# A recurrent scan by chunks in a two-block network: first products from unscaled weights, the normalization's root on VectorE, dummy products between the averages, and the chunks' ends read in place

**Trace summary.** One profiled execution on the slowest core, in us unless ns is written; L12 is line 12 of the kernel. 1 busy time (PEld: TensorE's weight loads), 2 busy tenths in 40 slices (PEclk: granted clock), 3 DMA queues, 4 the chain that ended last, 5 costly groups with the idle time before them and its releaser, 6 DMA issues.

```text
span 351.5 us, 4445 instructions
## 1 busy us (share of the span) xinstructions
PE 239.9 (68%) x1465; PEld 176.2 (50%) x1465; DVE 246.1 (70%) x423; ACT 122.5 (35%) x224; POOL 98.0 (28%) x137
## 2 busy tenths in 40 slices
PE   1086983845088698960785987908566793989994
PEld 1074773523043598950664767908456791332321
DVE  4979467798857200049799662379999599999994
ACT  3243333235224355623342553652233132131210
POOL 4002463259300492000053662001446313020000
PEclk9999898769659699995698998976895555699999
DMA  7100000000000000000000000000002971098611
GB/s 233 31 1 1 0 2 0 1 3 0 0 0 0 3 0 0 2 3 0 0 2 0 2 0 0 2 1 0 2 1 60 208 179 34 14 206 205 175 62 60
DMA packets 6635, 13.08 MB, mean 37 GB/s; under 512 B 2774, under 2 KB 3030, under 8 KB 6614
## 3 DMA queue, kind: packets, MB, share of 16 engines
q1 hardware_dynamic: 6470, 12.81, 14.4%
q10 hardware_dynamic: 144, 0.01, 0.0%
HBM read 2.32 MB, written 2.10 MB: 13 GB/s over the span
## 4 chain that ended last, share of the span: by engine, by line
PE 44%; DVE 40%; issue 5%; ACT 4%; POOL 3%; DMA 1%; DVEq 0%; SPq 0%; POOLq 0%; ACTq 0%
DVE var L316 5%; DVE sums L308 5%; PE ps L514 5%; PE ps L1149 4%; PE ps L807 4%; PE ps L1129 4%; PE ps L803 4%; PE ps L1045 2%; DVE xn L503 2%; PE ps L1059 2%; PE ps L980 2%; PE ps L907 2%; DVE gated L1583 2%; PE ps L1141 2%; DVE sd L324 2%
## 5 line engine op out<-in xcount | busy, mean ns | idle before, releaser
L514 PE MATMUL ps<-ident,xn 128*128 128x128 f32 x176 | 38.1, 359 | 69.8 <-DVE xn L503 38.5
L514 PEld LDWEIGHTS ps<-ident,xn 128*128 128x128 f32 x176 | 27.1, 186 | 83.4 <-issue 45.6
L688 POOL TENSOR_TENSOR gated<-gated,mask_c x16 | 20.9, 1328 | 57.8 <-DVE gated L1583 57.8
L705 POOL TENSOR_TENSOR x<-x,sg 128x512 f32 x16 | 20.9, 1309 | 42.7 <-DVE sg L1613 41.2
L316 DVE TENSOR_REDUCE var<-squares 128x32 f32<-128x1024 f32 (+1 forms) x24 | 26.9, 1119 | 0.0
L523 ACT ACTIVATE xt<-ps 128x512 f32<-128x512 f32 (+1 forms) x24 | 12.6, 525 | 40.1 <-PE ps L514 40.1
L1129 PE MATMUL ps<-gated,pick 96*128 96x512 bf16 x64 | 21.3, 421 | 2.6 <-ACT gated L1355 1.2
L840 ACT ACTIVATE gated_t<-ps,bn 128x128 f32<-128x128 f32 x56 | 18.0, 366 | 13.0 <-PE ps L807 11.0
L1583 DVE TENSOR_TENSOR gated<-ps,sg 128x512 f32<-128x512 f32 (+1 forms) x16 | 16.2, 1040 | 8.0 <-ACT sg L1300 7.8
L312 ACT ACTIVATE squares<-x 128x1024 f32<-128x1024 f32 x16 | 16.7, 1053 | 13.3 <-DVE x L1568 6.3
L688 POOL TENSOR_TENSOR gated<-gated,mask_a x8 | 11.1, 1384 | 34.5 <-DVE gated L1442 34.4
(11 more groups left out here) (254 smaller groups left out, 554.2 us busy)
## 6 DMA issues: line engine op xcount, KB each, us to landing
out_gate<-gated SPq DMA_DIRECT2D x32, 128.0 KB, 2.3
x_copies<-gated SPq DMA_DIRECT2D x32, 128.0 KB, 2.3
x<-in_x_dram SPq DMA_DIRECT2D x4, 512.0 KB, 5.6
out_dram<-x SPq DMA_DIRECT2D x8, 256.0 KB, 2.2
e_full<-in_L_ffn_expert_b_dram SPq DMA_DIRECT2D x12, 1.0 KB
mask_a<-in_L_conv_mask_dram SPq DMA_DIRECT2D x1, 64.0 KB, 6.9
mask_c<-in_L_conv_mask_dram SPq DMA_DIRECT2D x1, 64.0 KB, 1.8
w_x<-in_L_ffn_expert_w_dram SPq DMA_DIRECT2D x1, 32.0 KB
```

The lines of the kernel that those rows point to most:

```text
L514: ins = pe.transpose(bank(s)[:, t * P:(t + 1) * P], xn[:, s, t, :], ident[:, :])
L688: pool.tensor_tensor(v, v, m.to_broadcast([P, chans, n]), ALU.mult).then_inc(pj.masked, 1)
L705: pool.tensor_tensor(v, v, sg[:, s, :], ALU.add).then_inc(pj.added, 1)
```

**Starting point.**

- median of 3 runs: 352.62 us (352.32 to 354.21)
- the profiled execution's own time: 353.25 us
- its span, first to last instruction: 351.5 us
- mean granted TensorE clock: 0.837
- busy: TensorE, VectorE, ScalarE, GpSimd: 68%, 70%, 35%, 28%
- chain that ended last, by engine: PE 44%, DVE 40%, issue 5%, ACT 4%, POOL 3%

**Computes.**

```python
def _L0_ffn_ref(x, W, V, gamma, beta):          # x: (1, 16384, 32)
    Wx = jnp.einsum('bti,hi->bth', x, W)
    flat = Wx.reshape(B * T, H)
    mean = jnp.mean(flat, axis=0)
    var = jnp.var(flat, axis=0)
    Wx = ((flat - mean) * jax.lax.rsqrt(var + BN_EPS) * gamma + beta).reshape(B, T, H)
    def step(yt, wx_t):
        yt = jax.nn.sigmoid(wx_t + yt @ V.T)
        return (yt, yt)
    _, ys = jax.lax.scan(step, y0, jnp.swapaxes(Wx, 0, 1))
```

**Patch.**

1. **First products.** The two products that open the first sweep (step 4, no state to add) are made from `w_bt` and `x_cm` as soon as VectorE has left bank 2, before the statistics are finished. The sigmoid of that step gets the scale `bn[:, 8:9]` as well as the bias.
2. **The root.** The square root on ScalarE and the inversion and correction behind it are replaced by the integer-and-two-corrections form that the layer norms use (`root_of`, cut out of `take_rstd`), all on VectorE.
3. **Dummy products.** `idle_products(n)` issues n products of 512 bfloat16 columns into bank 1, which nobody reads: 3 before the first average, 2 before the second, 6 before the product with the diagonal. The averages move to bank 7, the scaled weights to bank 6.
4. **Ends in place.** The second sweep reads the last states from `y_cm` and not from `ends`. The wrap is a product of 127 columns written one column further. Its two `w_bs` products stand ahead of the wait, which is now for the last states of both streams themselves. `ends` is still copied for the comparison; ScalarE waits for the copies only before it writes step 15.

```diff
@@ sweep_pe
-            if first:
+            begin = FIRST + 1 if first else 1
+            if not first:
+                last = y_cm[:, 2 * CHUNK - 1, :]
                 for st in range(2):
-                    pe.matmul(summed(st, FIRST, FIRST % 2), w_bs[:, :], x_cm[:, CHUNK * st + FIRST, :],
-                              start=True, stop=True, skip_group_check=True).then_inc(stepped[st], 1)
-                begin = FIRST + 1
-            else:
-                pe.matmul(summed(0, 0, 0), w_bs[:, :], x_cm[:, 0, :], start=True, stop=False,
-                          skip_group_check=True)
-                pe.matmul(summed(0, 0, 0), v_next[:, :], ends[:, 1:P + 1], start=False, stop=False,
-                          skip_group_check=True)
-                pe.matmul(summed(0, 0, 0), v_wrap[:, :], ends[:, 0:P], start=False, stop=True,
+                    pe.matmul(summed(st, 0, 0), w_bs[:, :], x_cm[:, CHUNK * st, :], start=True, stop=False,
+                              skip_group_check=True)
+                if begun:
+                    begun()
+                pe.matmul(summed(0, 0, 0), v_next[:, :], last, start=False, stop=False, skip_group_check=True)
+                pe.matmul(summed(0, 0, 0)[:, 1:P], v_wrap[:, :], last[:, 0:P - 1], start=False, stop=True,
                           skip_group_check=True).then_inc(stepped[0], 1)
...
-                pe.matmul(summed(1, 0, 0), v_t[:, :], ends[:, P + 1:2 * P + 1], start=False, stop=True,
+                pe.matmul(summed(1, 0, 0), v_t[:, :], y_cm[:, CHUNK - 1, :], start=False, stop=True,
                           skip_group_check=True).then_inc(stepped[1], 1)
@@ TensorE, behind groups(pe, turn_group(pe, p_b), wx)
+            def idle_products(n):
+                for _ in range(n):
+                    pe.matmul(bank(1).rearrange("p (k o) -> p k o", o=P), ones_h[:, :],
+                              ones_b[:, :].unsqueeze(1).to_broadcast([P, GROUP, P]), start=True, stop=True,
+                              skip_group_check=True)
+            pe.wait_ge(p_b.used, GROUPS - 1)
+            for st in range(2):
+                pe.matmul(bank(2 + 2 * st)[:, 0:P], w_bt[:, :], x_cm[:, CHUNK * st + FIRST, :], start=True,
+                          stop=True, skip_group_check=True).then_inc(s_step[st], 1)
+            idle_products(3)
             pe.wait_ge(bn_dve, 1)
-            pe.matmul(bank(4)[:, 0:1], avg4[:, :], mv[:, 0:1], start=True, stop=True).then_inc(bn_pe, 1)
+            pe.matmul(bank(7)[:, 0:1], avg4[:, :], mv[:, 0:1], start=True, stop=True).then_inc(bn_pe, 1)
+            idle_products(2)
             pe.wait_ge(bn_dve, 2)
...
+            idle_products(6)
             pe.wait_ge(bn_dve, 3)
...
+            def first_swept():
+                for st in range(2):
+                    pe.wait_ge(s_state[st], SWEPT)
             sweep_pe(pe, s_step, s_state, -FIRST, True)
-            pe.wait_ge(ends_kept, 1)
-            sweep_pe(pe, s_step, s_state, SWEPT)
+            sweep_pe(pe, s_step, s_state, SWEPT, begun=first_swept)
@@ ScalarE
-            act.wait_ge(bn_var, 1)
-            act.activation(bn[:, 4:5], bn[:, 3:4], ACT.Sqrt).then_inc(bn_act, 1)
             act.wait_ge(bn_done, 1)
-            sweep_act(act, s_step, s_state, -FIRST, FIRST)
-            act.wait_ge(ends_kept, 1)
-            sweep_act(act, s_step, s_state, SWEPT)
+            for st in range(2):
+                act.wait_ge(s_step[st], 1)
+                act.activation(y_cm[:, CHUNK * st + FIRST, :], bank(2 + 2 * st)[:, 0:P], ACT.Sigmoid,
+                               bias=bn[:, 9:10], scale=bn[:, 8:9]).then_inc(s_state[st], 1)
+            sweep_act(act, s_step, s_state, -FIRST, FIRST + 1)
+            sweep_act(act, s_step, s_state, SWEPT, kept=lambda: act.wait_ge(ends_kept, 1))
@@ VectorE
             dve.wait_ge(bn_pe, 2)
-            dve.tensor_scalar(bn[:, 3:4], bank(4)[:, 0:1], EPS_LN, None, ALU.add).then_inc(bn_var, 1)
-            dve.wait_ge(bn_act, 1)
-            chain(dve, dve.reciprocal(bn[:, 5:6], bn[:, 4:5]))
-            chain(dve, dve.tensor_tensor(bn[:, 6:7], bn[:, 5:6], bn[:, 5:6], ALU.mult))
...
-            chain(dve, dve.tensor_tensor(bn[:, 8:9], bn[:, 7:8], rep_w[:, 328:329], ALU.mult))
+            chain(dve, dve.tensor_scalar(bn[:, 3:4], bank(7)[:, 0:1], EPS_LN, None, ALU.add))
+            root_of(dve, bn[:, 3:4], bn[:, 4:5], bn[:, 5:6])
+            chain(dve, dve.scalar_tensor_tensor(bn[:, 4:5], bn[:, 5:6], 1.5 * CUBIC, bn[:, 4:5], ALU.add, ALU.mult))
+            chain(dve, dve.tensor_tensor(bn[:, 8:9], bn[:, 4:5], rep_w[:, 328:329], ALU.mult))
             dve.tensor_scalar(diag[:, :], ident[:, :], bn[:, 8:9], None, ALU.mult).then_inc(bn_dve, 1)
```

More of the change, by code:

```diff
@@ L97, in build @@
         y_cm = gated_t[:, 0:C, :]
-        ends = sb("ends", [P, 2 * P + 1])
+        ends = sb("ends", [P, 2 * P])
         xd = gated[:, 0:C, :]
@@ L325, in take_var, with root_of @@
             take_rstd(dve, nm, p)
-        def take_rstd(dve, nm, p):
-            v, y, t = piece(nm, sd, p), piece(nm, rstd, p), piece(nm, newton, p)
+        def root_of(dve, v, y, t):
             chain(dve, dve.tensor_scalar(y.bitcast(I32), v.bitcast(I32), -0.5, ROOT, ALU.mult, ALU.add))
@@ L336, in take_rstd @@
             chain(dve, dve.scalar_tensor_tensor(t, t, -0.5 * CUBIC ** 3, v, ALU.mult, ALU.mult))
+        def take_rstd(dve, nm, p):
+            v, y, t = piece(nm, sd, p), piece(nm, rstd, p), piece(nm, newton, p)
+            root_of(dve, v, y, t)
             dve.scalar_tensor_tensor(y, t, 1.5 * CUBIC, y, ALU.add, ALU.mult).then_inc(nm.done, 1)
@@ L792, in flat, with sweep_pe @@
             return t[:, bass.ds(J, 1), :].rearrange("p a i -> p (a i)") if not isinstance(J, int) else t[:, J, :]
-        def sweep_pe(pe, stepped, state, base, first=False):
+        def sweep_pe(pe, stepped, state, base, first=False, begun=None):
             def summed(st, k, b):
@@ L833, in sweep_pe, with sweep_act @@
                     step(body * it + begin + 3 + k, (begin + 3 + k) % 2)
-        def sweep_act(act, stepped, state, base, first=0):
+        def sweep_act(act, stepped, state, base, first=0, kept=None):
             for k in range(first, CHUNK):
+                if kept and k == CHUNK - 1:
+                    kept()
                 for st in range(2):
@@ L843, in keep_ends @@
         def keep_ends(dve, signal):
[L845 to L846 removed]
+            dve.tensor_copy(ends[:, 0:P], y_cm[:, 2 * CHUNK - 1, :])
+            dve.tensor_copy(ends[:, P:2 * P], y_cm[:, CHUNK - 1, :]).then_inc(signal, 1)
         @block.tensor
@@ L1405, in _ @@
             dve.memset(v_wrap[:, :], 0.0)
-            dve.memset(ends[:, :], 0.0)
             dve.memset(lhs_b[0:C, 4, :], 0.0)
@@ L1521, in _ @@
             dve.wait_ge(bn_pe, 1)
-            chain(dve, dve.tensor_copy(bn[:, 0:1], bank(4)[:, 0:1]))
+            chain(dve, dve.tensor_copy(bn[:, 0:1], bank(7)[:, 0:1]))
             chain(dve, dve.tensor_tensor(bn[:, 1:2], mv[:, 0:1], bn[:, 0:1], ALU.subtract))
@@ L1537, in _ @@
             dve.wait_ge(bn_pe, 3)
-            dve.tensor_copy(w_bs[:, :], bank(4)[:, 0:P]).then_inc(bn_dve, 1)
+            dve.tensor_copy(w_bs[:, :], bank(6)[:, 0:P]).then_inc(bn_dve, 1)
             for st in range(2):
@@ L1544, in _ @@
                 dve.wait_ge(s_state[st], SWEPT + CHUNK)
-            dve.tensor_tensor(dif[:, 0:P], y_cm[:, 2 * CHUNK - 1, :], ends[:, 1:P + 1], ALU.subtract)
-            chain(dve, dve.tensor_tensor(dif[:, P:2 * P], y_cm[:, CHUNK - 1, :], ends[:, P + 1:2 * P + 1],
+            dve.tensor_tensor(dif[:, 0:P], y_cm[:, 2 * CHUNK - 1, :], ends[:, 0:P], ALU.subtract)
+            chain(dve, dve.tensor_tensor(dif[:, P:2 * P], y_cm[:, CHUNK - 1, :], ends[:, P:2 * P],
                                          ALU.subtract))
```

13 lines of the change are left out of this document (2 added, 11 removed).

**Predicted.** No single operation was taken to bound the kernel; its chain alternates between TensorE and VectorE. Terms of -1.5, -1.8 and -1.3 sum to -4.6 us, giving 348.7 from the profiled execution, 348.0 from the median; forecast 348.5, range 347.0 to 351.1.

**Outcome.** Faster: a run takes 1.3% less time than it did.

The changed kernel takes 349.11 us (median of 19 runs, 348.34 to 352.99); the kernel before took 354.12 us in the 19 runs beside them (352.32 to 356.93). The ratio is 0.9874, with a 95% interval of 0.9842 to 0.9907: 1.3% faster. The means differ by 4.5 us, the medians by 5.0.

What follows compares the result with a forecast made beforehand.

Steps and rivals of the forecast that it cites:

- The sum: Over the scan: start of the sweep -1.5, clock -1.8 and border between the sweeps -1.3, together -4.6 us.
- Start of the sweep: Aggregation to first product with a state: early products, no table load, root +0.54 included; 120.71 becomes 119.2, -1.5 us.
- The scale operand: First sigmoid of the first sweep: its scale might cost another 0.1 us, with 0.7 us of cover left.
- Clock: First steps of the first sweep: three steps at full clock take 2.85 us instead of 4.62, -1.8 us.
- Ends: Border between the sweeps: last states read in place, distance from step 15 to step 1 3.55 to 2.28, -1.27 us.
- What the dummies hold up: Ahead of the averages on TensorE: the first three dummies end at 113.6, with 0.2 us to spare.
- the worse of the two durations: Dummies before the averages: 0.38 us each without overlap, so three end at 114.1 and cost 0.3 us.
- the clock falls all the same: Rival, first sweep: clock drops despite the dummies, leaving 1.9 us won with the ends; 351.3 or 350.7 us; chance 0.15.
- Given back later: Rival, behind the scan: clock falls hit other work, one more costing 2.7 us at most, giving 351.2 us; chance 0.08.
- the clock doesn't come back: Rival, sweeps: clock falls in the averages and stays low, 0.71 us more per step, kernel slower; chance 0.02.
- second 1.38 us: Draining that the Trainium skill adds to a 1.28 us table load; the prediction, following the trace, did not count it.

Runs made afterwards that it cites:

- root_alone: The kernel before with only the root moved to VectorE as in the change; ratio to before 0.9983, stage 37.60 us.
- first_alone: The kernel before with only the early first products, sigmoid scale and bank moves; square root on ScalarE, no dummies, ends copied; ratio to before 0.9935.
- sqrt_kept: The changed kernel with the square root back on ScalarE, inversion and correction behind it; median 348.72 us, stage 33.32 us, 33.18 in a second run.
- no_dummies: The changed kernel without its 11 dummy products, all else kept; ratio to the kernel before 0.9958, stage 36.28 us.
- dummies_alone: The kernel before with the 11 dummy products and the averages in bank 7, nothing else; ratio to before 1.0015, stage 37.69 us.
- dummies_filled: The kernel before with the 11 dummies, averages in bank 7 and 6 more dummies in the table load's hole; ratio to before 1.0007, stage 35.81 us.
- ends_undone: The changed kernel with the second sweep reading the ends from their copies again, w_bs products behind the wait; ratio to the kernel before 0.9948.

**Why the prediction was right.**

*The sum.* It said -4.6 us for the stage, and the stage gave -4.30; 348.5 us for the whole, and it is 349.11. The three terms below measure 4.39 together; the other 0.09 are in the second sweep, which the prediction called untouched and which takes 15.42 us from the product of step 1 to the end of the stage and not 15.33.

That the whole came within 0.6 us is in part luck. The 4.6 were taken from 353.25 and from a median of three runs, 352.62; the 19 runs have 354.12, and from there the same sum gives 349.5. The stage and what is behind it won 238.07 - 234.10 = 3.97 us in the profiles, and the medians differ by 5.0, the means by 4.5. What lies between 3.97 and these is most likely from ahead of the scan, where the executions differ and the change touches nothing but the memset. So a base about 1 us too low and a median about 1 us lower than the stage accounts for have nearly cancelled; the terms of the stage owe nothing to that.

*Start of the sweep:* -1.5 said, 7.27 - 5.76 = 1.51 measured. In it the root costs 0.53 (0.54 said), and the early products and the missing load give the rest. The prediction let the root and the load stand together; the runs part them. Either takes the load off the chain: root_alone has none in the scan, and in first_alone and sqrt_kept it is there and hidden. Once the early products are made, the root adds only its own cost. In this kernel the root on VectorE is a loss of 0.4 to 0.5 us of stage, and no measurable one of the whole.

The scale operand, for which no row had a price, made a sigmoid 0.09 us longer (0.45 in L1290, 0.37 in L840 of the kernel before), as allowed.

*Clock:* -1.8 said, 4.62 - 2.84 = 1.78 measured. The prediction put it down to the dummies and the early products together. The runs bear that out, more sharply than it was put: no_dummies and dummies_alone each lose the clock. The dummies need the hole of the table load closed, which the early products do without the root (sqrt_kept); whether the root alone would do it beside the dummies was not run. The early products need the dummies. Of the dummies, the last six are needed.

*Ends:* -1.27 said, 3.55 - 2.45 = 1.10 measured. The mis-sized step is the start of the shift product, expected 0.04 us after the last sigmoid; it came 0.15 after it (133.38 + 0.62 = 134.00, then 134.15), and 1.19 us lie between it and step 1 where the sum had 1.12.

*What the dummies hold up:* nothing, as said, at 0.22 us each; the worse of the two durations, with the 0.3 us that it would cost, did not occur.

*The rivals.* That the clock falls all the same was priced at 1.9 us won; no_dummies, which makes it happen, won 1.73 of stage, and 0.83 to the end of the span. "Given back later" came true in small, 0.33 us behind the stage, with no more half clock there than before (79 us in both), and in full in dummies_filled (4.9 us), which shows that its price, 2.7 at most, was too low. That the clock doesn't come back did not occur in the sweeps. On the table load the trace had been taken against the Trainium skill (ScalarE: Activation LUTs, What ACT_TABLE_LOAD costs), and sqrt_kept agrees with the trace: no second 1.38 us shows behind the load, since the sigmoid follows it by 0.30.

What stays open: why the clock falls at this or that place ahead of the scan from one execution to the next, and whether the whole profits from the 0.4 us of sqrt_kept in some share of the executions. The runs here don't tell the two kernels apart.

**What to carry to other kernels.**

Look where TensorE is left idle, stretch by stretch, before counting dummy products: eleven of them only put off the fall of the clock, from 4.2 to 7.1 us after the aggregation, while the table load's hole stood behind them, and five without the last six did not even do that. The runs do not part the length of a hole from the busy time around it. When an operation is moved off the chain, ask which wait the table load in front of the next function hangs on; an early operand can hide the load without changing the function. And where stages behind begin at half clock, measure the stage and the whole, since small wins ahead of them may not arrive.

**What the runs showed of the hardware that I had not expected.**

- A float32 copy of 128 x 128 on VectorE took 0.22 us alone, 0.44 when it started beside one of GpSimd's `e_bias` operations (kernel before), and 1.07 to 1.08 when it started beside a cast to `pick` (ends_undone, changed). In each it ended 0.08 to 0.09 us after that operation of GpSimd. A wait that held the casts back brought it to 0.22.
- With the same instructions ahead of it, but for a memset in some kernels, the scan began between 112.67 and 117.05 us, by how long the clock had been low in the stages ahead (27.3 to 37.5 us). The stage itself repeated to 0.01 us in the changed kernel and to 0.14 in sqrt_kept.
- Products of ones in bfloat16, half of whose weights are zeros, held the clock at 2.4 GHz (dummies_filled: 1.00 from the aggregation to the end of the stage, where dummies_alone, with six fewer, fell).
